# TensorE's projection moved ahead of the last two row-score tiles in each attention head

## The diff under test

In TensorE's queue, the row-score tiles 2 and 3 of head h+1 move from ahead of the projection (or output half, or turn) to behind it, directly ahead of the context of head h-1. Nothing else changes: no wait, no bank, no other engine's order.

```diff
@@ -759,9 +759,6 @@
                                 scores_qk(b, h + 1, 0)
                                 scores_qk(b, h + 1, 1)
                             scores_kq(b, h)
-                            if more:
-                                scores_qk(b, h + 1, 2)
-                                scores_qk(b, h + 1, 3)
                             if h % HG < 3:
                                 n, what = ((g + 1, V), (g + 2, Q), (g + 2, K))[h % HG]
                                 if not last or n < G:
@@ -770,6 +767,9 @@
                                 output(b - 1, g, turn(b, h))
                             elif not first and g == 2:
                                 transposes(b - 1, turn(b, h))
+                            if more:
+                                scores_qk(b, h + 1, 2)
+                                scores_qk(b, h + 1, 3)
                             if not first or h >= 1:
                                 context(*earlier(b, h, 1))
                             if h % HG == 1 and (not first or h >= HG):
```

## What the kernel has to compute

```python
def _L0_attn_ref(x, wqkv, wo):          # b = 8, s = 512, H = 16, D = 64
    qkv = jnp.einsum('bsh,hf->bsf', x, wqkv).reshape(b, s, 3, H, D)
    q, k, v = (qkv[:, :, 0], qkv[:, :, 1], qkv[:, :, 2])
    q = rope_alternate(q, pos)
    k = rope_alternate(k, pos)
    q = q / jnp.sqrt(jnp.float32(D)).astype(q.dtype)
    logits = jnp.einsum('bqhd,bkhd->bhqk', q, k)
    probs = jax.nn.softmax(logits + causal, axis=-1)
    ctx = jnp.einsum('bhqk,bkhd->bqhd', probs, v).reshape(b, s, H * D)
    return jnp.einsum('bsf,fh->bsh', ctx, wo)

x = x + ga * _L0_attn_ref(h, L0_attn_wqkv, L0_attn_wo)
h = _layernorm(x, axis=-1) * (1 + cb) + sb
x = x + gb * _L0_ffn_ref(h, L0_ffn_Wg, L0_ffn_Wu, L0_ffn_Wd)
```

## Baseline

| | us |
|---|---|
| time, median of 3 runs (lowest, highest) | 3072.36 (3071.56, 3072.47) |
| the profiled execution, its own time | 3071.63 |
| its span in the trace | 3069.8 |
| TensorE matmuls busy in the span | 2888.3 (94%) |
| VectorE busy | 1874.0 (61%) |
| ScalarE busy | 955.3 (31%) |
| GpSimd busy | 947.2 (31%) |
| TensorE busy in 300 to 900 us, inside the attention stage | 566.88 of 600 |
| VectorE busy there | 393.18 of 600 |

### One profiled run, no edit

One profiled execution on the slowest core, in us unless ns is written; L12 is line 12 of the kernel. 1 busy time (PEld: TensorE's weight loads), 2 busy tenths in 40 slices (PEclk: granted clock), 3 DMA queues, 4 the chain that ended last, 5 costly groups with the idle time before them and its releaser, 6 DMA issues.

```text
span 3069.8 us, 50674 instructions
## 1 busy us (share of the span) xinstructions
PE 2888.3 (94%) x20112; PEld 1593.7 (52%) x20112; DVE 1874.0 (61%) x3396; ACT 955.3 (31%) x1455; POOL 947.2 (31%) x708
## 2 busy tenths in 40 slices
PE   3799999999997499999999999999999999999999
PEld 2467777767766344444444444444444444444444
DVE  7666666666665366556556656556655655665655
ACT  2465566566565211111111111111111111111112
POOL 3377677767775211111102201101111110210120
PEclk8899999999999699999999999999999999999999
DMA  3333343234333110100100100010010010010002
GB/s 137 101 111 92 98 118 110 84 111 118 98 103 113 68 36 0 42 1 0 42 1 0 41 1 0 0 43 1 0 41 1 0 42 1 0 41 1 0 0 96
DMA packets 93183, 145.12 MB, mean 47 GB/s; under 512 B 6352, under 2 KB 54480, under 8 KB 92880
## 3 DMA queue, kind: packets, MB, share of 16 engines
q1 hardware_dynamic: 93008, 142.64, 15.1%
HBM read 100.67 MB, written 41.94 MB: 46 GB/s over the span
## 4 chain that ended last, share of the span: by engine, by line
PE 65%; issue 0%; DVE 0%; DVEq 0%; ACT 0%; ACTq 0%
PE bank L80 22%; PE bank L82 22%; PE bank L81 22%; DVE x_all L1412 0%; PE bank L1288 0%; DVEq L1195 0%; ACT yT L1315 0%; DVE acc L1338 0%; DVEq L1407 0%; DVEq L1412 0%; ACT silu_t L1300 0%; ACTq L1305 0%; DVEq L1409 0%; ACT L1298 0%; ACTq L1315 0%
## 5 line engine op out<-in xcount | busy, mean ns | idle before, releaser
L1296 ACT ACTIVATE silu_t<-bank,g_unscale 128x512 f32<-128x512 f32 x512 | 352.1, 688 | 1635.3 <-PE bank L82 1635.3
L1325 DVE SCALAR_TENSOR_TENSOR mid<-bank,mid_scale,silu_t 128x512 f32<-128x512 f32 x512 | 384.3, 751 | 772.1 <-PE bank L82 772.1
L1113 POOL TENSOR_TENSOR p_lo<-p,p_hi 128x1280 f16<-128x1280 f32 x128 | 340.7, 2661 | 204.7 <-ACT p_hi L1014 189.8
L80 PE MATMUL bank<-hT_hi,w_even 128*128 (+1 forms) x1024 | 388.9, 380 | 7.8 <-ACT silu_t L1300 7.6
L1330 DVE TENSOR_TENSOR mid_lo<-mid,mid_hi 128x512 f16<-128x512 f32 x512 | 384.0, 750 | 17.6
L81 PE MATMUL bank<-hT_lo,w_even 128*128 (+1 forms) x1024 | 388.9, 380 | 0.0
L82 PE MATMUL bank<-hT_hi,w_even 128*128 (+1 forms) x1024 | 388.9, 380 | 0.0
L80 PE MATMUL bank<-hT_hi,w_odd 128*128 (+1 forms) x1024 | 388.1, 379 | 0.0
L81 PE MATMUL bank<-hT_lo,w_odd 128*128 (+1 forms) x1024 | 388.1, 379 | 0.0
L82 PE MATMUL bank<-hT_hi,w_odd 128*128 (+1 forms) x1024 | 388.1, 379 | 0.0
L1328 DVE CAST mid_hi<-mid 128x512 f16<-128x512 f32 x512 | 261.4, 511 | 17.6
(11 more groups left out here) (190 smaller groups left out, 5050.9 us busy)
## 6 DMA issues: line engine op xcount, KB each, us to landing
rows<-qk_split SPq DMA_DIRECT2D x64, 512.0 KB, 3.4
w_even<-rows SPq DMA_DIRECT2D x128, 256.0 KB, 4.3
w_even<-rows SPq DMA_DIRECT2D x128, 128.0 KB, 2.6
w_f<-wg SPq DMA_DIRECT2D x10, 1024.0 KB, 5.0
w_f<-wu SPq DMA_DIRECT2D x10, 1024.0 KB, 7.2
w_f<-wd SPq DMA_DIRECT2D x10, 1024.0 KB, 9.6
x_all<-x SPq DMA_DIRECT2D x8, 512.0 KB, 9.0
x_t<-x SPq DMA_DIRECT2D x8, 512.0 KB, 5.9
```

The source lines that it names most:

```text
L80: nc.tensor.matmul(out, s[0], m[0], start=first, stop=False)
L1113: nc.gpsimd.tensor_tensor(p_lo[:, h % 2, :], p32[:, h % 2, :], p_hi[:, h % 2, :], ALU.subtract).then_inc(p_lo_done, 1)
L1296: nc.scalar.activation(silu_t[:, j % RING], g_bank[j % 2][:], ACT.Silu, scale=g_unscale[:, p:p + 1]).then_inc(silu_done, 1)
L1325: nc.vector.scalar_tensor_tensor(mid32[:, j % 2], u_bank[j % 2][:], mid_scale[:, p:p + 1], silu_t[:, j % RING], ALU.mult, ALU.mult).then_i ...
```

## Measured

| | before, us | after, us |
|---|---|---|
| time, median | 3072.06 | 3230.48 (3229.68 to 3231.19) |
| TensorE busy, 300 to 900 us | 566.88 | 480.72 |
| VectorE busy, 300 to 900 us | 393.18 | 317.12 |

A forecast was written before the change was run, and what follows sets the result against it. TensorE was taken to set the pace in the attention stage, some 6.5 us a head. Sum: 3072 + 158 (new waits) - 25 (waits covered) = 3205 us, 8 times in 10 between 3165 and 3245.

The forecast's parts named there:

- the mechanism of the loss: Attention stage: TensorE must stand idle between its last row scores and the context, which waits for VectorE's division; 146 to 168 us.
- The count of heads: Attention stage: 112 of the 128 heads have work between row scores and context: 12 first, 90 middle, 10 last batch.
- The wait in each: TensorE ahead of the context: 1.3 to 1.5 us lost in each of 112 heads, 146 to 168 us.
- What comes back: TensorE's waits for the first two maxima and part of the context-column split, covered by the projection: 25 us together.
- The clock: TensorE's granted clock should hold, as a stretch busy only 14.47 of 20 us kept 1.00.
- The other side: VectorE reaches last maxima and division early; waits on row maxima and context columns vanish: 3012 us; faster by over 0.2%: 0.04.

## Looking back

### Why the prediction was right, and which term was too small

The change made the kernel slower, 3072.06 to 3230.48 us (ratio 1.0516, interval 1.0497 to 1.0534). The forecast was 3205 us, between 3165 and 3245. The direction and the mechanism of the loss were right; the wait in each head was sized too small, and of what comes back the clock's part was not foreseen.

**The main cause.** VectorE's queue has a fixed order: the four maxima of the next head's row scores, then the reciprocal and the division that empty the context bank. TensorE's context of the previous head waits for that division. Before, TensorE sent out all row scores and then a projection, so the maxima and the division passed under the projection. After, the last two row scores stand directly ahead of the context, and TensorE idles while VectorE does two maxima (1.16 us together), the reciprocal and the division. Shown by a run: with the division placed between the maxima of tiles 1 and 2 on VectorE, and TensorE's order left as in the change, the kernel took 3073.05 us, so 157 of the 158 us were gone. On the old order of TensorE the same edit gave 27 us (3045.53 us), so 131 of the 158 us hang on where the division stands. TensorE's waits ahead of the context grew with the change from 29.0 to 206.3 us over the row of heads (from the first head's transposed scores to the last's), and fell to 2.6 us with the division moved. In the trace after, all 127 contexts that need a division start within 0.25 us of its end, before only 24.

The Trainium skill, in "PSUM — Partial Sum Buffer", section "Engine vs sequencer instructions", says that the queues of VectorE, ScalarE and GpSimd are strictly first in, first out. The traces agree: the division never ran ahead of a maximum that stood before it. In one head of the kernel after VectorE was idle for 2.55 us until 620.85 us, though the context that the division reads had ended at 615.69 us.

**The rival that the waits name.** The profile puts 65 of the 103 waits ahead of the context, in 150 to 1,000 us, down to GpSimd's low half of the probabilities. But the low half that a context reads was ready at least 2.15 us before that context started. With three quarters of its work left out (2.61 to 0.79 us an instruction) the kernel still took 3226.02 us, and the same waits carried VectorE's name. A releaser is inferred from what ended last, and here another head's instruction happened to end then.

**The count of heads: right.** The prediction took 112 heads, those with other work between their scores and the context. The trace shows it but for the very first head, which has no context: head 15 of a sequence, with none, stays at 5.78 us; heads with a projection or an output half go from 6.2 to 8.0, from 7.1 to 8.5 or from 9.3 to 11.0 us.

**The wait in each: too small.** It was put at 1.3 to 1.5 us, from 27.4 us in 21 waits of the kernel before, read as 1.3 us in each head that has nothing between its scores and the context. That mean mixes two kinds. In the middle sequences head 15, the last, has nothing there and waited 1.60 us; head 11 has a short turn to columns there and waited 0.72 us. After, TensorE waits 170.4 us in 103 times between 150 and 1,000 us, 1.65 us each. The one head that was read in the kernel before had 1.53 us from the last row score to the end of the division, and to that comes 0.15 us from there to the context's start. Over the row of heads the waits ahead of the context grew by 177 us, where 158 were forecast: this term is 19 of the 25 us that were missing.

The Trainium skill, in "Perfetto Trace Analysis", section "Per-instruction lifecycle: what the profiler-reported window actually captures", says that the time in which a semaphore update travels to the waiting engine lies outside the recorded spans. The traces agree so far as there is a gap between VectorE's recorded end and TensorE's start, 0.15 us as the median of 127; they do not show what it is made of.

**What comes back: the sum about right, its parts not.** The prediction took 25 us for the waits on the first maxima and on the split of the context columns, which the projection now covers. TensorE's idle time ahead of the row scores fell by 20 us, from 29.7 to 9.5 us: by 9 us on the maxima and by 11 us on the context columns. Of the 19.3 us on the context columns the 7.8 us ahead of the last head stayed (8.2 us after), and six waits of 1.9 us, one in head 14 (of 0 to 15) of each middle sequence, went.

The clock gave back another 7 us or so, which the prediction did not see. Before, the granted clock fell to 0.50 behind five of these six waits. In one of these heads the 12 matmuls of the projection took 4.28 us, from 547.21 to 551.49 us, where 12 that start 0.21 to 0.22 us apart, as those at full clock do, take 2.6. Head 14 took 10.1 to 10.2 us in the five sequences with the fall and 8.5 in the one without; after, it takes 8.0 in all six. Five falls at 1.7 us are 8.5 us; after, one fall is left, which cost 1.4 us (9.98 us in that head against 8.54 in the same head of the other sequences).

So the idle time grew by 157 us (177 more, 20 less), the clock gave back about 7 us, and the row of heads grew by 159.2 us. The remaining 9 us or so are likely the overlap of matmuls that each new wait breaks: heads such as 0 lost 1.80 us for a wait of 1.69 us. No run isolates that. Heads such as 1 and 5 lost less, 1.46 us, since the row score of tile 3 had waited 0.30 us there for the first maxima. The prediction also put the stage at some 6.5 us a head before; it is 7.0 (112.2 us for 16), and its sum does not use this.

**The clock: held, but for one fall.** With an idle stretch of 1.62 to 1.69 us in nearly every head the granted clock was 1.00 as a mean over 300 to 900 us (0.99 before). It was 0.50 once in that stretch, from about 317.7 to 321.1 us, behind a wait of 2.04 us. That the clock should hold was the forecast; that the kernel before had five such falls to lose was not in it.

**The other side did not happen.** The strongest way to a faster kernel was that VectorE came early enough. It could not, since the maxima it does ahead of the division were themselves made late by the move. Even with the division moved out of their way the new order of TensorE gains nothing: 3073.05 us against 3045.53 us with TensorE's order as before and the same VectorE, 27.5 us slower. With both edits TensorE waits 33.7 us in 200 to 950 us at the projections and turns, which come earlier, while the engines that read their bank pair or make their input come later. With the old order it has none of these waits, but 22.0 us of others in that stretch, where the new order has 8.0 us besides the 33.7. So the waits make up about 20 of the 27.5 us, and what the rest is was not isolated by a run.

### What to carry to other kernels

Work placed between a producer's last output and a consumer that needs another engine's answer is a cover; before moving it, follow the other engine's queue from that output to the answer and add up all that stands between, also what belongs to another head. If the order is to change on one engine, change it on the other too: the reciprocal and division placed ahead of the last two maxima gave 27 us on the old order (ratio 0.9912) and 157 us on the new one. Before a mean wait is carried over to other places, look at whether it is one kind of wait: 1.3 us was the mean of 1.60 and 0.72. Where a wait has several conditions, compare the start with the end of each candidate over all its instances; a constant distance (0.15 us in 127 of 127) tells more than the name of the releaser.

### What the runs showed of the hardware that was not expected

The granted clock fell to 0.50, the 1.2 GHz level, after a single wait of 1.92 us with a few short matmuls behind it. In that head the low level lasted from about 547.5 to 551 us and cost 1.7 us. The length of the wait alone does not sort the cases: of six waits of 1.90 to 1.92 us in the same place of the kernel before, five were followed by a fall and one, until 771.02 us, was not. In the kernel after, one wait of 2.04 us was followed by a fall, and the waits of 1.62 to 1.69 us, which came in nearly every head, were not. With only tile 3 moved behind the projection, a wait of 1.85 us until 311.37 us was not followed by one either.

The Trainium skill, in "TensorE: Matmul & The Clock Gate", section "What's actually happening", says that idle time of TensorE lets its clock be gated to half. The windows here agree in the level, 0.50. What separates the waits with a fall from those without stays open.
